# Cross- and self-attention as one program, with values in two steps and a deferred scatter

**Profile.** The page is one execution under the profiler, slowest core; times in us unless marked ns, Lnnn a source line. Parts: engine busy times, 40 slices in busy tenths (PEclk is TensorE's granted clock), DMA queues, the critical chain, the costliest instruction groups (busy, mean ns, idle before and its releaser), DMA issues. The chain is left out here.

```text
span 1529.1 us, 39131 instructions
## 1 busy us (share of the span) xinstructions
PE 1388.4 (91%) x16479; PEld 858.3 (56%) x16479; DVE 1024.3 (67%) x1801; ACT 850.1 (56%) x1146; POOL 351.7 (23%) x496
## 2 busy tenths in 40 slices
PE   4999999999999999999999998498777649999997
PEld 2445555555555555555555543254554338888887
DVE  5677777777777776777878970564554346766665
ACT  2347777776777776777767787123445233323321
POOL 5213333100333000332000000702334243322200
PEclk8999999999999999999999999698999869999999
DMA  7745555423555333555322200483200073222200
GB/s 279 264 157 197 189 185 186 141 94 107 165 173 172 123 114 103 162 193 171 123 78 78 84 2 2 164 298 112 87 10 24 22 233 101 76 69 69 69 1 28
DMA packets 83996, 187.49 MB, mean 123 GB/s; under 512 B 10264, under 2 KB 39800, under 8 KB 81784
## 3 DMA queue, kind: packets, MB, share of 16 engines
q1 hardware_dynamic: 69528, 140.96, 27.4%
q10 hardware_dynamic: 11424, 38.80, 7.7%
q0 software_dynamic: 2880, 5.38, 1.4%
HBM read 136.57 MB, written 47.97 MB: 121 GB/s over the span
## 5 line engine op out<-in xcount | busy, mean ns | idle before, releaser
L768 DVE TENSOR_REDUCE max_parts<-ring 128x1 f32<-128x512 f32 x1024 | 642.5, 685 | 195.4 <-PE ring L531 194.8
L692 ACT ACTIVATE prob<-score 128x1024 f32<-128x1024 f32 x512 | 521.4, 1025 | 104.1 <-PE score L577 104.0
L590 PE MATMUL low<-prob,val 128*17 128x256 f32 x4096 | 320.5, 385 | 0.3 <-ACT head_out L686 0.2
L531 PE MATMUL ring<-stack,qs 64*128 64x512 f32 x1024 | 274.7, 495 | 9.1 <-DMA stack<-mask_rows 8.1
L531 PEld LDWEIGHTS ring<-stack,qs 64*128 64x128 f32 x1024 | 111.6, 183 | 220.5 <-issue 119.0
L577 PEld LDWEIGHTS score<-qs,stack 64*128 64x128 f32 x2048 | 214.1, 185 | 27.4 <-ACT prob L692 15.2
L577 PE MATMUL score<-qs,stack 64*128 64x256 f32 x2048 | 226.0, 282 | 0.0
L312 POOL CAST k_part<-k_full 128x256 fp32r<-128x256 f32 x134 | 53.5, 399 | 353.1 <-ACT k_full L658 308.8
L495 PE MATMUL ring<-ctxr,weights 128*32 128x256 f32 x1792 | 117.3, 379 | 0.0
L590 PEld LDWEIGHTS low<-prob,val 128*17 128x17 f32 x4096 | 68.0, 95 | 70.7 <-ACT prob L692 0.6
L314 POOL TENSOR_TENSOR k_part<-k_full,k_part 128x256 fp32r<-128x256 f32 x134 | 98.6, 736 | 10.8
(11 more groups left out here) (222 smaller groups left out, 1896.1 us busy)
## 6 DMA issues: line engine op xcount, KB each, us to landing
stack<-k_parts SPq DMA_DIRECT2D x192, 256.0 KB
ctxr<-in_ctx ACTq DMA_DIRECT2D x72, 512.0 KB, 3.6
k_parts<-k_part SPq DMA_DIRECT2D x64, 512.0 KB, 4.0
e_w<-in_L_ffn_W SPq DMA_DIRECT2D x16, 1024.0 KB, 7.4
s_stack<-attn_parts SPq DMA_DIRECT2D x48, 256.0 KB, 4.1
attn_parts<-s_stage SPq DMA_DIRECT2D x16, 256.0 KB, 3.5
attn_parts<-s_prob SPq DMA_DIRECT2D x16, 256.0 KB, 4.1
qs<-q_parts SPq DMA_DIRECT2D x36, 64.0 KB
```

The lines of the kernel that those rows point to most:

```text
L531: pe.matmul(bank[:], qs[64 * j:64 * j + ROWS, V % QU, pair, qh * P:(qh + 1) * P], stack[V % 2][64 * j:64 * j + ROWS, pair, chunk * 512:(ch ...
L590: mm = pe.matmul(acc[32 * hq:32 * hq + DH + 1, :], val[U // QU % 2][:, kt, 4 * (U % QU) + hq, :], prob[s % 4][:, hq % 2, hq // 2, :], star ...
L692: act.activation(prob[s % 4][:], score[s % 2][:], ACT.Exp).then_inc(exp_done, 1)
L768: dve.tensor_reduce(max_parts[:, m // NMAX % 2, 4 * j + 2 * pair + qh, chunk:chunk + 1], ring[SLOT["max", m] % RING][:], AX.X, ALU.max).th ...
```

**Starting point.**

| what | value |
|---|---|
| time, median of 3 | 1528.6 us (1526.81 to 1530.09) |
| the profiled execution / its span | 1530.86 us / 1529.1 us |
| TensorE busy / VectorE / ScalarE / GpSimd | 1388.4 / 1024.3 / 850.1 / 351.7 us |
| TensorE, 960 to 970 us | 0.00 us busy, granted clock 0.66 |
| TensorE, 970 to 980 us | 6.61 us busy, granted clock 0.50 |
| TensorE, 1010 to 1020 us | 10.00 us busy, granted clock 1.00, DMA share 0.90 |
| TensorE, 1060 to 1080 us (loop) | 15.64 us busy of 20, granted clock 0.83 |
| VectorE reciprocals of the last unit's denominators | 948.89 to 950.68 us |
| cross output projection (`project_out`) on TensorE | starts 952.65 us, takes 5.42 us |
| self-attention's 48 steps | first scores 1046.28 us, last values 1205.91 us |
| `e_shared` waits for VectorE's `e_h_lo` | 16.7 us in all |

**Task.**

```python
x = x + xattn(layernorm(x), ctx, ctx, mask, ...)   # x (4, 256, 256), ctx (4, 4096, 256), 16 heads of 16, fp32
x = x + attn(layernorm(x), ...)    # causal, two softmaxes: y = (att1 - lam * att2) @ v, then a norm over each head
x = x + ffn(layernorm(x), ...)
# ffn: 8 experts, 512 tokens each, FF 1024
gathered = x[tok]
h = gelu(einsum('ecd,edf->ecf', gathered, W1) + b1)
out_e = einsum('ecf,efd->ecd', h, W2) + b2
weighted = out_e * combine_weights[tok, e]
out = zeros_like(x).at[tok].add(weighted)
```

**Change tried.**

`cross_stage` becomes `cross_programs`, which returns the engines' programs; a new `attention_stage` runs them and the self-attention in one block. SBUF is cut in three regions, in which tiles of self-attention lie over tiles of cross-attention that are free from the last unit on (regions 0 and 1) or after its last value matmul (region 2). The loads of `x1` (batches 0 to 2) and of the weights, the constants, the clearing of stack 0 and the centring of the value weights wait only for the scores of the unit before the last. The first projections run while the last unit's denominators are on VectorE; the cross output projection comes after the third piece.

```diff
-            spread_den(NU - 1)
-            project_out(B - 1)
+            return spread_den, project_out
...
-            pe.wait_ge(built, 2)
+            spread_den, project_out_cross = cross.tensor(pe)
+            spread_den(NU - 1)
+            pe.wait_ge(cross.max_read, NMAX * NU)
+            pe.wait_ge(cross.job_read, cross.last_job)
+            pe.wait_ge(cross.extra_read, cross.unit_read)
             for b in range(2):
                 for k in range(7):
                     piece(b, k)
+                    if (b, k) == LAST_OUT:
+                        project_out_cross(B - 1)
...
+            cross.sync(sp)
             half = PACK2["wqk"]
+            sp.wait_ge(cross.scored, KT * (NU - 1))
+            sp.wait_ge(cross.x1_stored, 16 * (B - 1))
+            sp.dma_start(x_in[:, 0:NT - 2, :], x1.rearrange("b (t p) d -> p (b t) d", p=P)[:, 0:NT - 2, :]).then_inc(x_loaded, 16)
```

ScalarE and VectorE, at the seam:

```diff
+            take_acc(NU - 1)
             act.wait_ge(var_done, 1)
-            act.activation(std_x[:, 0:2], var_eps[:, 0:2], ACT.Sqrt).then_inc(std_done, 1)
-            piece(0, 0)
+            act.activation(std_x[:, 0:NT - 2], var_eps[:, 0:NT - 2], ACT.Sqrt).then_inc(std_done, 1)
+            take_extra("X", NU - 1)
...
+            turn_den = cross.vector(dve)
+            dve.wait_ge(cross.scored, KT * (NU - 1))
+            dve.wait_ge(x_loaded, 16)
+            variances(0, NT - 2)
             centre_values()
...
+            inverse_x(0, 0, NT - 2)
+            normalize(0)
+            for part in range(4):
+                turn_den(NU - 1, part)
```

In the maxima the mask covers only the diagonal 128 columns, and comes after the products:

```diff
-                        tri = mask_q[rows, s, P * (1 - qh):2 * P]
-                        pe.matmul(bank[j].rearrange("p (n k) -> p n k", n=np_), ident_q[rows, s, :],
-                                  tri.unsqueeze(1).broadcast_to([64, np_, P * (qh + 1)]), start=(s == 0), stop=False)
...
+                        diagonal = bank[j].rearrange("p (n k) -> p n k", n=np_)[:, :, nk - P:nk]
+                        mm = pe.matmul(diagonal, ident_q[rows, s, :], mask_q[rows, s, :].unsqueeze(1).broadcast_to([64, np_, P]),
+                                       start=False, stop=(s == 1))
```

`weigh` is called once for the row sums and once, a step later, for the values; the work per batch that followed moves to later steps:

```diff
-                    if values_at(b, n):
-                        weigh(*values_at(b, n))
-                    if b > 0 and n == 3:
-                        variances(b - 1)
+                    if b > 0 and n == 4:
+                        variances(b - 1)
+                    if dens_at(b, n):
+                        weigh(*dens_at(b, n), True)
+                    if values_at(b, n):
+                        weigh(*values_at(b, n), False)
...
-                    if b > 0 and n == 7:
+                    if b > 0 and n == 9:
                         project_out(b - 1)
```

In `moe_stage` the scatter of an expert's last tile moves behind the hidden layer of the next expert (before the first expert it adds zeros):

```diff
                         mm.then_inc(hidden, 1)
+                    scatter_last_of_previous(n)
                     pe.wait_ge(h_split, FC * n + FC + 2)
...
-                    scatter(n, ST - 1)
...
             expert_pairs(pe, body)
+            scatter(E - 1, ST - 1)
```

More of the change, by code:

```diff
@@ L2 @@
 import math
+from collections import namedtuple
 from contextlib import ExitStack
@@ L148, in ring_order @@
         order += [("max", m) for m in max_tiles_at(d)[2:]]
-    order += [("X", NU - 1), ("W", B - 1)]
+    for last in (("X", NU - 1), ("W", B - 1)):
+        while len(order) % RING != RING - 1:
+            order.append(("none", len(order)))
+        order.append(last)
     return order
@@ L155, in max_job, with allocator, sb, close @@
     return n // 8, (n // 4) % 2, (n // 2) % 2, n % 2
-def cross_stage(nc, x, ctx_t, packed, packed_q, mask, mask_rows, q_parts, k_parts, x1):
+REGIONS = (25600, 94208, 92160)
+Cross = namedtuple("Cross", "sync gpsimd tensor scalar vector scored pv_done exp_done max_read job_read extra_read x1_stored x_done "
+                            "unit_read bias_read last_job")
+def allocator(nc, memory, prefix):
+    used = []
+    def sb(name, shape, dt):
+        used.append((math.prod(shape[1:]) * (2 if dt == BF16 else 4) + 31) // 32 * 32)
+        return memory.enter_context(nc.sbuf_tensor(prefix + name, shape, dt))
+    def close(region):
+        left = REGIONS[region] - sum(used)
+        assert left >= 0, (region, left)
+        if left:
+            memory.enter_context(nc.sbuf_tensor(f"{prefix}unused{region}", [P, left // 4], F32))
+        used.clear()
+    return sb, close
+def cross_programs(nc, ctx, ident, score, ring, low, x, ctx_t, packed, packed_q, mask, mask_rows, q_parts, k_parts, x1):
     JOBS, VISITS = projections()
@@ L170, in cross_stage @@
     NT = NTOK // P
-    with ExitStack() as ctx:
-        def sb(name, shape, dt):
-            return ctx.enter_context(nc.sbuf_tensor(name, shape, dt))
+    VALS = KT * H * (DH + 1)
+    with ExitStack() as memory:
+        sb, close = allocator(nc, memory, "")
         def sem(name):
             return ctx.enter_context(nc.semaphore(name))
[L178 to L198, removed]
         mask_i = sb("mask_i", [P, P], I32)
-        qs = sb("qs", [P, QU, 2, NQ], F32R)
-        prob = [sb(f"prob{i}", [P, 2, 2, NQ], F32) for i in range(4)]
         weights = sb("weights", [P, sum(PACK.values())], F32)
@@ L233, in cross_stage @@
         x_out = sb("x_out", [P, 2, D], F32)
-        score = [psum(f"score{i}", [P, 2, 2, NQ]) for i in range(2)]
-        ring = [psum(f"ring{i}", [P, 512]) for i in range(RING)]
-        low = psum("low", [P, 2, NQ])
+        close(0)
+        stack, val_flat = [None, None], [None, None]
+        stack[0] = sb("stack0", [P, 2, NK], F32R)
+        val_flat[0] = sb("val0", [P, VALS], F32)
+        ctxr = [sb(f"ctxr{i}", [P, DC, CW], F32) for i in range(CSLOT)]
+        k_full = [sb(f"k_full{i}", [P, KC], F32) for i in range(2)]
+        k_part = [sb(f"k_part{i}", [P, 2, CW], F32R) for i in range(KSLOT)]
+        close(1)
+        stack[1] = sb("stack1", [P, 2, NK], F32R)
+        val_flat[1] = sb("val1", [P, VALS], F32)
+        qs = sb("qs", [P, QU, 2, NQ], F32R)
+        prob = [sb(f"prob{i}", [P, 2, 2, NQ], F32) for i in range(4)]
+        close(2)
+        val = [v[:].rearrange("p (k h d) -> p k h d", k=KT, h=H) for v in val_flat]
+        spare = val_flat[1]
+        xn = spare[:, 0:2048].rearrange("p (t d) -> p t d", t=NT)
+        xnT = spare[:, 2048:4096].rearrange("p (c t) -> p c t", c=DC)
+        wq_rep = spare[:, 4096:6144].rearrange("p (c n) -> p c n", c=DC)
+        mask_f = spare[:, 6144:6272]
+        mask_one = spare[:, 6272:6400]
+        mask_hi = spare[:, 6400:6528].bitcast(F32R)
+        mask_lo = spare[:, 6528:6656].bitcast(F32R)
+        q_full = spare[:, 6656:6912]
+        q_hi = spare[:, 6912:7168].bitcast(F32R)
         acc = low[:, 0, :]
@@ L510, in free_slot @@
                 r = SLOT[entry]
-                if r >= RING:
-                    kind, n = ORDER[r - RING]
+                before = r - RING
+                while before >= 0 and ORDER[before][0] == "none":
+                    before -= RING
+                if before >= 0:
+                    kind, n = ORDER[before]
                     if kind == "max":
@@ L807, in _ @@
                     max_tile(m)
-            for part in range(4):
-                turn_den(NU - 1, part)
+            return turn_den
+        return Cross(sync, gpsimd, tensor, scalar, vector, scored, pv_done, exp_done, max_read, job_read, extra_read, x1_stored, x_done,
+                     EXTRA["X", NU - 2] + 1, EXTRA["W", B - 1] + 1, len(JOBS))
 VD = 2 * DH
@@ L855, in values_at, with squares_at @@
     return (b - 1, NG - 1) if b > 0 else None
+def values_at(b, n):
+    return dens_at(b, n - 1) if n % 3 == 2 else None
+def squares_at(b, n):
+    return dens_at(b, n - 2) if n % 3 == 0 and n > 0 else (b - 1, NG - 2) if n == 0 and b > 0 else None
 def pieces_between(b, k):
@@ L890, in self_ring @@
                 then.extend([("S", 2 * b - 2), ("S", 2 * b - 1)])
-            if b > 0 and n == 7:
+            if n == 9 and b + 1 < B:
+                then.append(("N", b + 1))
+            if b > 0 and n == 9:
                 then.append(("C", b - 1))
@@ L894, in self_ring, with attention_stage @@
     return first, then
-def self_stage(nc, x1, packed, lambdas, parts, x2, xn2):
+def attention_stage(nc, x, ctx_t, packed_cross, packed_q, mask, mask_rows, q_parts, k_parts, x1, packed, lambdas, parts, x2, xn2):
     NT = NTOK // P
@@ L909, in self_stage @@
     with ExitStack() as ctx:
-        def sb(name, shape, dt):
-            return ctx.enter_context(nc.sbuf_tensor("s_" + name, shape, dt))
+        ident = ctx.enter_context(nc.sbuf_tensor("ident", [P, P], F32))
+        score4 = [ctx.enter_context(nc.psum_tensor(f"score{i}", [P, 2, 2, NQ], F32)) for i in range(2)]
+        ring3 = [ctx.enter_context(nc.psum_tensor(f"ring{i}", [P, 512], F32)) for i in range(RING)]
+        low = ctx.enter_context(nc.psum_tensor("low", [P, 2, NQ], F32))
+        cross = cross_programs(nc, ctx, ident, score4, ring3, low, x, ctx_t, packed_cross, packed_q, mask, mask_rows, q_parts, k_parts, x1)
```

(152 more changed lines are left out.)

172 lines of the change are left out of this document (56 added, 116 removed).

**Forecast.** The prediction took TensorE's idle time to set the time at three places: 27.5 us for the seam, 13.5 us for loop and maxima, 7 us for experts, 48 us from 1528.6 to about 1481 us, range 1466 to 1499 us.

**After the run.** Change in run time: -4.1%.

The changed kernel takes 1465.71 us (median of 4, 1465.05 to 1466.27) beside 1527.7 us before (median of 4); the ratio is 0.9594, 95% interval 0.9577 to 0.961. The profiled executions have spans of 1463.3 and 1529.1 us, so the traces show 65.8 us to account for, 3.8 us more than the medians.

The account below looks back on a forecast made before the run.

Parts of the forecast that it names:

- the seam: Between cross- and self-attention: set-up under the last unit brings first transpose near 950.5 us, first maxima near 979.5 us, 27.5 us less.
- the maxima ahead: Self-attention's maxima before the loop: 1.5 us less, in part through fewer stretches below full clock.
- the experts: Last scatter moves into the wait behind the next hidden layer, which starts 1.0 us earlier; seven times, 7 us less.
- the loop's term: Self-attention's loop: half a `weigh` fits while VectorE reduces, and the mask is narrower; 12 us less.
- The stack loads: At the seam: they follow the splits and move equally; binding at DMA share near 0.9 was part of the slower case.
- fewer stretches below full clock: Loop and maxima ahead: named as part of their 12 us and 1.5 us, without a size of its own.
- The strongest way to end slower: Stack loads give the seam back, separate row sums and values delay maxima, deferred scatter delays one-hot columns: 1534 us.

**Why the prediction was wrong in size.**

The prediction said 1481 us, between 1466 and 1499 us; 1465.71 us was measured, from 1527.7 us before. The change acts at three places, and the forecast gave 27.5 us to the seam between cross- and self-attention, 13.5 us to self-attention's loop with the maxima ahead of it, and 7 us to the experts. Measured in the traces were 29.7, 23.5 and 11.7 us. The places were right and the waits nearly so; the sum of 48 us was too small. The step that failed is the loop's term, 12 us for 23.2 us. It counted waits, and put no number on what TensorE's clock would give back; that same missing term, and no larger saving of waits, also lifted the experts.

**The main cause of the outcome** is that TensorE no longer stands still at two places of self-attention. From the last value matmul of cross-attention to self-attention's first maxima it took 59.9 us before (25.53 + 34.41) and 30.2 us after, 29.7 us less; the loop of 48 steps took 159.6 us and takes 136.4 us, 23.2 us less. With self-attention's set-up (its loads, constants and clears) moved back behind the last unit of cross-attention the kernel took 1480.53 us in place of 1465.71 us, and with the values multiplied again in the step of the row sums 1489.31 us.

**The seam** was forecast at 27.5 us less and gave 29.7 us. That the first transpose would wait only for a square root and a normalization was right (forecast at 950.5 us; it came 3.1 us after the last value matmul). With the set-up moved back, 13.2 us of that gap returned, some 6 us of them (an estimate from its rows) because VectorE now does other set-up ahead of the first normalization. The other 9.2 us did not return; in the rows the load of `x1` no longer stands behind the output projection and the change of program, and is issued at once after the last value matmul and not 15.5 us later. The stack loads did not bind: the first maxima came 29.7 us earlier relative to the last value matmul, right behind the last projection.

The stretch from the first transpose to the first maxima had held a wait of 5.2 us for the centred value weights; it went from 34.4 to 27.1 us, with 3.6 us of output projection now inside it. So the other matmuls there took 5.7 us less (7.3 + 3.6 - 5.2), at a granted clock of 1.00 in place of 0.79. Five other runs with the same projections there took 28.8 to 30.0 us, with the same 1.4 us of idle time and a granted clock of 0.89 to 0.94. The forecast of 27.5 us is what those runs give (26.9 to 28.0 us); the 1.7 to 2.9 us more of this trace are its clock. Why it stayed at full speed here and fell there is not known, and nothing in the forecast asked for it: that part is luck. The four executions of the changed kernel lie within 1.2 us of each other; the trace shows one of them.

A part of the old seam was not read in the prediction. GpSimd cleared the stacks while VectorE worked on the first batches, and two tiny VectorE instructions took very long there. Timeline of the kernel before (start, us, engine):

```profile
963.48 7.04 POOL L1079 MEMSET s_stack<- 128x2048 f32 x4
...
966.55 4.71 DVE L1531 TENSOR_SCALAR s_var_eps<-s_mv 128x2 f32<-128x2 f32 x1
...
983.48 4.76 DVE L1543 TENSOR_SCALAR s_v_mean<-s_v_mean 128x32 f32<-128x32 f32 x1
```

The first ended at 971.26 us, when GpSimd's run of clears, which went on without a break to 971.24 us, had ended. Elsewhere in this trace an instruction of the same form takes 0.17 us. The second fed the 5.2 us wait for the value weights; after the change it takes 0.33 us, between short instructions of GpSimd. By these durations, an estimate, some 9 us of the old seam (4.5 and 4.4 us) were such blocks. Another order of the clears might have saved them without the rest of the change; no run tests it. The block did not vanish with the change. It now falls on a normalization that TensorE does not wait for. Timeline after:

```profile
959.63 7.04 POOL L1114 MEMSET s_stack<- 128x2048 f32 x4
...
961.21 5.60 DVE L1521 TENSOR_SCALAR s_xn<-s_x_in,s_mv,s_rstd_x 128x256 f32<-128x256 f32 x1
```

The same instruction took 4.42 us in each of the six other traces of the joined program, and ended some 0.15 us after the clears each time. The Trainium skill, page "SBUF — State Buffer", section "Who interferes with whom", says that a VectorE `tensor_scalar`, when it runs in the mode that takes both ports, and a GpSimd instruction block each other fully. No row shows the mode; that a block took place agrees with these durations. The page's section "SBUF: two separate sides" has the one that starts first hold the ports for its whole instruction. One case fits a wait for a single instruction: `s_var_eps` at 977.76 us in the kernel before took 1.12 us and ended with the clear that was running. In the nine others VectorE waited through several clears in a row (each 1.76 us), until the run of them had ended, and there the measurement decides.

**The loop** is the term that was mis-sized: 12 us were forecast, 23.2 us measured, and 1.5 us for the maxima ahead, where 0.3 us came. The mechanism was right: half of the row sums and values fits in the time in which VectorE reduces. With values and row sums in one step again the loop took 153.9 us, with the mask over all columns again 138.4 us, with both 159.8 us, which is the old length. The count of 12 us was a count of waits, and 14.4 us of waits went (37.9 to 23.5 us). What the sum left nearly out is the busy time: 8.8 us less. Of that, 3.3 us returned with the full mask, at nearly the same clock (0.94). And with the values in one step, the same matmuls were busy for 117.6 us at a granted clock of 0.91, and 112.9 us at 0.95 with the values in two steps. So 4.7 us were the clock alone. The prediction mentioned "fewer stretches below full clock" and gave them no term; the rows for one existed, since the clock stood at 0.83 in the loop's first part.

**The experts**, where the adding of an expert's last rows (its last scatter, 16 matmuls) moved into the wait behind the next expert's hidden layer, were forecast at 7 us less and gave 11.7 us. The limit was read rightly: the next hidden layer meets VectorE and starts 1.0 us earlier, not 1.9 us. But the hidden layer then took 11.18 us in place of 10.92 us, and a period without a slow stretch went from 33.35 to 32.57 us, 0.8 us. Over the seven periods 11.1 us went, of which 5.9 us are slow stretches; the move itself gave the other 5.2 us, less than the 7 us forecast. The 5.9 us were again the clock, which the forecast had at nothing. Before, four of the eight experts took 7.4 to 7.5 us for the 48 matmuls that take 6.0 us in the others, 1.42 to 1.50 us each and 5.9 us in all, with a granted clock of 0.62 to 0.67 right behind the 2.1 us in which TensorE waited. With the scatter put back two experts did so again and the stage took 299.6 us; with 16 matmuls of zeros added in the gap none did, the stage took 296.4 us, and the kernel 1473.21 us in place of 1478.05 us. Work that serves nothing made the kernel faster. In all, 6 of 16 experts behind the open gap were slow, and none of 48 where the gap held matmuls, which shows that the gap is what lowers the clock. It does so only at times: the other experts had the same gap and ran at full clock.

**Outside the sum**: the tail of self-attention grew by 1.4 us. VectorE now copies the variances out before ScalarE takes their root, and the wait for the last `rstd` grew from 2.4 to 4.0 us. The stretch up to the last value matmul of cross-attention was 2.3 us shorter in this trace. The other runs with this same program there had 944.5 to 949.2 us, so no cause is claimed.

**The strongest way to end slower**, in which stack loads give the seam back while separate row sums delay the maxima and the moved scatter delays the one-hot columns, did not occur. The first maxima start as soon as the last projection ends. The waits for VectorE's maxima fell from 17.9 to 13.2 us. No wait of TensorE for one-hot columns stands in the trace.

**What to carry to other kernels.**

Price a wait of TensorE twice: its own length, and what the matmuls behind it lose if the granted clock falls there; read this from the same group of matmuls at two places of the trace (6.0 and 7.5 us here). Before a set-up or a tail is called serial by nature, ask which memory and which engine it needs and from when they are free; here both were free during the last unit. Work moved into a gap is worth the smaller of the gap and what the next limit leaves (the hidden layer starts 1.0 us earlier here, for 1.92 us moved), plus the clock that the filled gap keeps.

**What was not expected of the hardware.**

- A wait of 2.1 us on TensorE was followed in some experts, not in others, by a stretch at 1.2 GHz: 48 matmuls in 7.5 us in place of 6.0 us. With the scatter put back the kernel spread over 1475.2 to 1483.8 us, with the gap filled over 1472.2 to 1473.6 us.
- A VectorE instruction on 128x32 elements took 4.76 us while GpSimd cleared tiles back to back, and 0.33 us in the changed kernel. Nine such long instructions stand in the eight traces, and each ended within 0.15 us after the run of clears.
- The same projections at the seam, behind the same wait of 1.88 us, ran at a granted clock of 1.00 in one trace and 0.89 to 0.94 in five others.
